# Expert rows counted from the expert's first row, and probabilities multiplied in two pieces

**Profiler page.** The page is one execution under the profiler, slowest core; times in us unless marked ns, Lnnn a source line. Parts: engine busy times, 40 slices in busy tenths (PEclk is TensorE's granted clock), DMA queues, the critical chain, the costliest instruction groups (busy, mean ns, idle before and its releaser), DMA issues.

```text
span 1315.4 us, 35148 instructions
## 1 busy us (share of the span) xinstructions
PE 1225.6 (93%) x8236; PEld 1120.7 (85%) x8237; DVE 1025.5 (78%) x3797; ACT 852.1 (65%) x3147; POOL 675.5 (51%) x1034
## 2 busy tenths in 40 slices
PE   8989999999857999999999899999997489999997
PEld 7979999999746899999988799999986379999996
DVE  4769999999997666666656699999999756666664
ACT  4558888888853666666654688888887244444442
POOL 2413766666763344444453247777777614444444
PEclk8999999999988999999998999999999699999998
DMA  6001222224544344444450012222264224444443
GB/s 193 28 12 46 83 78 66 83 82 146 166 148 124 67 79 77 73 74 76 76 103 9 21 58 79 82 71 78 83 205 145 97 53 80 81 75 77 77 74 52
DMA packets 98214, 110.95 MB, mean 84 GB/s; under 512 B 11825, under 2 KB 88881, under 8 KB 98097
## 3 DMA queue, kind: packets, MB, share of 16 engines
q1 hardware_dynamic: 71504, 73.68, 18.8%
q0 software_dynamic: 26592, 35.93, 15.9%
HBM read 62.05 MB, written 47.51 MB: 83 GB/s over the span
## 4 chain that ended last, share of the span: by engine, by line
PE 66%; DVE 22%; issue 5%; ACT 2%; DMA 2%; POOL 1%; POOLq 1%; DVEq 0%; SPq 0%; PEldq 0%; PEld 0%; ACTq 0%
PE SC L534 10%; PE SC L536 10%; PE SC L535 10%; PE PT L763 5%; DVE PTl L1049 4%; PE YB L534 3%; PE YB L535 3%; PE YB L536 3%; DVE EX L1107 3%; PE MB L536 3%; PE MB L535 3%; PE MB L534 2%; PE PT L655 2%; PE SC L637 2%; DVE nmx L1059 2%
## 5 line engine op out<-in xcount | busy, mean ns | idle before, releaser
L868 ACT ACTIVATE EX<-SC,nmx 128x77 f32<-128x77 f32 x1024 | 319.3, 346 | 57.4 <-DVE nmx L1059 56.1
L868 ACT ACTIVATION_READ_ACCUMULATOR EX<-SC,nmx 128x1 f32 x1024 | 232.5, 228 | 0.0
L534 PE MATMUL YB<-VW,PTh 128*128 128x264 f32 x640 | 191.7, 300 | 2.0 <-DVE PTl L1049 2.0
L1553 POOL DMA_INDIRECT x_between<-yt,spot x71 | 110.4, 1555 | 150.5 <-DMA x_between<-yt,spot 115.3
L1553 POOL DMA_INDIRECT out<-yt,spot x71 | 109.6, 1544 | 151.4 <-DMA out<-yt,spot 84.1
L535 PE MATMUL YB<-VW,PTh 128*128 128x264 f32 x640 | 185.0, 289 | 0.0
L536 PE MATMUL YB<-VW,PTl 128*128 128x264 f32 x640 | 184.6, 288 | 0.0
L1508 POOL DMA_INDIRECT expert_rows_in<-xn,slot x128 | 142.3, 1112 | 51.7 <-issue 49.3
L534 PE MATMUL SC<-A,xTh 128*128 128x462 f32 (+1 forms) x384 | 142.1, 370 | 2.9 <-DVE xTl L1181 2.1
L535 PE MATMUL SC<-A,xTh 128*128 128x462 f32 (+1 forms) x384 | 136.2, 355 | 0.0
L536 PE MATMUL SC<-A,xTl 128*128 128x462 f32 (+1 forms) x384 | 136.1, 354 | 0.0
(11 more groups left out here) (306 smaller groups left out, 3623.0 us busy)
## 6 DMA issues: line engine op xcount, KB each, us to landing
xgt<-expert_rows_in SPq DMA_DIRECT2D x142, 132.0 KB, 2.5
Wraw<-in_up SPq DMA_DIRECT2D x16, 512.0 KB, 4.2
Wraw<-in_dn SPq DMA_DIRECT2D x16, 512.0 KB, 5.2
xin<-in_x SPq DMA_DIRECT2D x32, 128.0 KB, 2.1
xr<-in_x SPq DMA_DIRECT2D x32, 128.0 KB
x_between<-x SPq DMA_DIRECT2D x32, 128.0 KB, 2.2
xin<-x_between SPq DMA_DIRECT2D x32, 128.0 KB, 2.1
xr<-x_between SPq DMA_DIRECT2D x32, 128.0 KB
```

The lines of the kernel that those rows point to most:

```text
L534: mm(ps, hi_w, hi_m, start=first, stop=False)
L868: m = f(EX[:, q, h * NKEY:(h + 1) * NKEY], SC[g][:, k:k + NKEY], ACT.Exp, bias=nmx[:, q, h:h + 1], accum_out=esum[:, q, h:h + 1])
L1553: g.indirect_dma_start(out=x, out_offset=bass.IndirectOffsetOnAxis(ap=spot[:, t.slot(4), :], axis=0), in_=yt[:, t.slot(4), :], in_offset=N ...
```

**Timings so far.**

| what | value |
|---|---|
| time, median of 3 runs | 1319.03 us (1318.14 to 1319.92) |
| the profiled execution's own time | 1317.13 us |
| its span in the profile | 1315.4 us |
| PE, DVE, ACT, POOL busy in the span | 1225.6, 1025.5, 852.1, 675.5 us |
| DVE EX L1107 (`normalize`), 192 instructions | 116.1 us busy |
| chain of waits that ended last, PE and DVE | 66%, 22% of the span |

**Computes.**

```python
x = x + jnp.tanh(g_xattn[0]) * _L0_xattn_ref(_layernorm(x, axis=-1), ctx_768, ...)
x = x + jnp.tanh(g_ffn[0]) * _L0_ffn_ref(_layernorm(x, axis=-1), ...)
x = x + jnp.tanh(g_xattn[1]) * _L1_xattn_ref(_layernorm(x, axis=-1), ctx_768, ...)
x = x + jnp.tanh(g_ffn[1]) * _L1_ffn_ref(_layernorm(x, axis=-1), ...)
...
    # attention, 16 heads, 77 keys per batch, x of (4, 1024, 256)
    probs = jax.nn.softmax(scores, axis=-1)
    out = jnp.einsum('bhsk,bhkd->bhsd', probs, v)
...
    # first layer's router
    scores = jax.nn.sigmoid(xf @ gate_w.T)
    _, sel = jax.lax.top_k(scores + expert_bias, TOP_K)
```

**Change tried.** The running sum `msum` begins, for expert e, at e times 32 instead of 0 (`per_e[:, 2, :]` holds e times CAP). TensorE sums it over 128 rows, so the rank comes with e times CAP already in it, and the reduction over `ohr` writes `slot` directly; the multiply and add that made `slot` is gone. The first table instruction subtracts e times CAP again. TensorE waits once more per step, for the start value. The pieces of `normalize` are heads 0 to 7 and 7 to 16; the second piece adds 2 to its semaphore, and the third, which stood near the end of the step, is gone.

```diff
--- before.py
+++ after.py
@@ -43,7 +43,7 @@
 TPB = S // P
 HEADS = ((0, 6), (6, 12), (12, 16))
 CHUNKS = ((0, 4), (4, 8), (8, NCH))
-PIECES = ((0, 7), (7, 14), (14, 16))
+PIECES = ((0, 7), (7, 16))
 FC = F // P
 WCOL = KC * F
 WROW = KC * F + FC * D
@@ -404,7 +404,7 @@
 
         RA = (12, 7)
         RA0 = (0, RA[0] * NT)
-        RB = (3, 5)
+        RB = (2, 4)
         RB0 = (0, RB[0] * NT)
         TAB = 28
         META = 5
@@ -525,7 +525,7 @@
                 for _ in range(n):
                     mm(SC[0][:], w, m, start=True, stop=True)
 
-            pe.wait_ge(c_set, 3)
+            pe.wait_ge(c_set, 2)
             turn_over(28, idle[:, 0:P], idle[:])
 
             for l in range(LAYERS):
@@ -685,6 +685,7 @@
                         pe.wait_ge(ra_d, t.done(RA0[l], RA[l]))
                         if s.at(-6).exists(NT):
                             pe.wait_ge(rb_d, t.at(-1).done(RB0[l], RB[l], less=RB[l] - 1))
+                        pe.wait_ge(c_set, 3 + l)
                         mm(MB[:, E:2 * E], one_b[:], msum[:, t.slot(2), :], start=True, stop=False)
                         mm(MB[:, E:2 * E], tri[:], sent[:, t.slot(2), :], start=False, stop=True).then_inc(rk_d, 1)
                     turn_probs(0)
@@ -954,7 +955,6 @@
             v = nc.vector
             v.memset(idle[:], 0.0).then_inc(c_set, 1)
             v.memset(neghalf[:], -0.5).then_inc(c_set, 1)
-            v.memset(msum[:, 0, :], 0.0).then_inc(c_set, 1)
 
             def kv_inputs_low(l, which):
 
@@ -1105,7 +1105,7 @@
                             dve.wait_ge(rc_d, r.done(T0))
                         e = EX[:, r.slot(2), a * NKEY:z * NKEY].rearrange("p (h k) -> p h k", k=NKEY)
                         v.tensor_tensor(e, e, rinv[:, r.slot(2), a:z].unsqueeze(2).broadcast_to([P, z - a, NKEY]),
-                                        ALU.mult).then_inc(nrm_d, 1)
+                                        ALU.mult).then_inc(nrm_d, 1 + k)
 
                     if in_y:
                         dve.wait_ge(yc_d, t.done(T0))
@@ -1155,13 +1155,11 @@
                     probs_low(0)
                     if in_b:
                         after_b(1)
-                        v.tensor_reduce(rt[:, qb, TOPK:], ohr[:, qb], AX.X, ALU.add).then_inc(rb_d, 1)
+                        with nc.allow_low_precision(reason="a row number plus zeros"):
+                            v.tensor_reduce(slot[:, tb.slot(4), :], ohr[:, qb], AX.X, ALU.add).then_inc(rb_d, 1)
                     if r.exists(NT):
                         normalize(0)
                     if in_b:
-                        after_b(2)
-                        v.scalar_tensor_tensor(out=slot[:, tb.slot(4), :], in0=meta_b[:, M_E:M_E + TOPK], scalar=float(CAP),
-                                               in1=rt[:, qb, TOPK:], op0=ALU.mult, op1=ALU.add).then_inc(rb_d, 1)
                         if l == 1:
                             dve.wait_ge(gx_d, tb.done())
                             v.reciprocal(ex2[:, qb, 5:6], ex2[:, qb, 4:5]).then_inc(rb_d, 1)
@@ -1171,7 +1169,7 @@
                         wait(dve, scat[ta.slot(4)], ta.at(-4).dmas(4, l * NT // 4, 2))
                         v.tensor_copy(meta_a[:, M_E:M_E + TOPK], i8[:, qa, 0:TOPK]).then_inc(ra_d, 1)
                     if in_b and l == 1:
-                        after_b(4)
+                        after_b(3)
                         v.scalar_tensor_tensor(out=meta_b[:, M_W:M_W + TOPK], in0=ex2[:, qb, 2:4], scalar=ex2[:, qb, 5:6],
                                                in1=tg[:, LAYERS + l:LAYERS + l + 1].broadcast_to([P, TOPK]),
                                                op0=ALU.mult, op1=ALU.mult).then_inc(rb_d, 1)
@@ -1211,8 +1209,6 @@
                         gate(dve, "dve", st1, n.done(T0))
                         wait(dve, zb_d, 2 * n.done(T0, less=2))
                         v.bn_aggr(mv[:, 0, n.slot(2), :], bst[:, 0, n.slot(2), :]).then_inc(ag1, 1)
-                    if r.exists(NT):
-                        normalize(2)
                     if in_a and l == 0:
                         after_a(TOP[l] + 4)
                         v.tensor_tensor(ohw[:, qa], oh[:, qa], sig.unsqueeze(1).broadcast_to(both), ALU.mult).then_inc(ra_d, 1)
@@ -1254,8 +1250,8 @@
                 for q in range(2):
                     v.memset(EX[:, q, HK:HKP], 0.0).then_inc(pad_set, 1)
                 v.memset(xn2[:, :, M_ID + 1:RW], 0.0).then_inc(pad_set, 1)
-                if l == 1:
-                    v.memset(msum[:, 0, :], 0.0).then_inc(c_set, 1)
+                dve.wait_ge(c_ones, 14)
+                v.tensor_scalar(msum[:, 0, :], per_e[:, 2, :], 1.0 / P, None, ALU.mult).then_inc(c_set, 1)
 
                 attention_steps(dve, attention, -1, NT + 5)
 
@@ -1264,7 +1260,7 @@
                     dve.wait_ge(tab_d, TAB * l + k)
 
                 dve.wait_ge(cnt_d, l + 1)
-                v.tensor_copy(nrow[:], XB[:, 0:E]).then_inc(tab_d, 1)
+                v.tensor_tensor(nrow[:], XB[:, 0:E], per_e[:, 2, :], ALU.subtract).then_inc(tab_d, 1)
                 after(1)
                 v.tensor_scalar(ci[:, 0, :], nrow[:], P - 1.0, None, ALU.add).then_inc(tab_d, 1)
                 v.tensor_scalar(per_e[:, 1, :], nrow[:], -float(P), None, ALU.add).then_inc(tab_d, 1)
```

**Effect.** The edit hardly moved the run time (-0.36%).

The changed kernel takes 1313.80 us (median of 20 runs) where the kernel before takes 1318.15 us (20 runs, of which the 1319.03 us above is the median of the first three); the ratio is 0.9964, with a 95% interval of 0.9956 to 0.9973. The traced execution has a span of 1312.7 us against 1315.4.

A forecast was written before the change was run, and what follows sets the result against it. Layer 0's attention steps were taken as bound by VectorE, layer 1's other steps by TensorE. A net 0.10 us a step over some 33 steps gave 3.3 us off, hence 1315.8 us, 8 times in 10 between 1313.0 and 1318.6.

The forecast's parts named there:

- main step: Layer 0's attention steps: VectorE sets the pace, about 0.23 us per step above TensorE's floor, so removed VectorE work shortens them.
- the main term: Attention steps, mostly layer 0's: net 0.10 us a step off VectorE over some 33 steps, 3.3 us in all.
- Layer 0 is paced by VectorE, and every start-to-start distance removed there counts: Layer 0's attention steps: VectorE busy 180.78 of 182.74 us, so 0.10 us less VectorE work shortens each step by that.
- the forecast's sum: VectorE per attention step: slot 0.07 and third piece 0.20 us saved, second piece 0.17 us longer, net 0.10 us.
- About 33 steps gain, among them those with expert weights: Most of layer 0's attention steps and those preparing expert weights gain 0.10 us each, 3.3 us in all.
- In layer 1's other steps TensorE sets the pace and nothing is won: Layer 1's attention steps without expert weights: TensorE busy all 110.14 us of 13 steps, so no gain.
- the way to the other side that was named: TensorE's additional wait and later last maxima cost 0.1 to 0.2 us in 64 steps, near 1323 us; slower chance 0.10.
- the later last maxima: Attention steps: the larger second piece puts the last maxima about 0.1 us later; ScalarE was expected not to be held up.
- The tables and the first memset change by next to nothing: Table instructions and first memset, outside the steps' main work: claimed to change by next to nothing.

**Why the prediction was right in its number and wrong in its main step.**

The forecast was 1315.8 us, 1313.0 to 1318.6 as its range, from some 3.3 us taken off the kernel before's 1319.03, and faster with a chance of 0.57. The time fell by 4.35 us (1318.15 to 1313.80, ratio 0.9964). Direction and range hold; the main term does not. That the number still came out is luck in good part: layer 0's 25 steps, forecast to gain some 2.5 us, lost 1.5, and the steps with expert weights, forecast to gain about 1 us, gained over 4.

**Main cause of the gain.** It is the end of layer 1's attention, six steps in which VectorE and GpSimd also prepare the expert weights: 66.4 us before, 62.7 after. With the change made in layer 1 alone the kernel took 1312.88 us beside 1317.40, the ratio of the whole change (0.9964); made in layer 0 alone, 1317.29 us, no difference that can be measured. Over the five such steps before the last one in each layer, layer 0 gives 1.6 us and layer 1 gives 2.6. VectorE is idle for only 3.5 of the 114.3 us of these ten steps before. It has less work there, about 0.10 us a step by start-to-start distances, and it waits less for GpSimd: adding up by how much its instructions last longer than the lower quartile of the same line and shape in the trace (differences over 0.06 us), the ten steps fall from 16.6 to 14.2 us, 2.4 of the 4.2 us gained. That these waits are the cause inside the steps is read from the traces; no run took GpSimd's weight instructions away. The clearest case is one step of layer 1 of 12.01 us before and 10.67 after: two small instructions were held in it until GpSimd's weight instruction ended, and one of the two holds is gone, because GpSimd's instruction now comes second and waits itself. Both halves of the change do this to about the same degree: with the slot part alone (the slot instruction gone, three pieces kept) these ten steps are 2.5 us shorter, with the pieces alone (two pieces, the slot instruction kept) 2.3 us, with both 4.2.

**"Layer 0 is paced by VectorE, and every start-to-start distance removed there counts": wrong.** This is the step that failed. VectorE is hardly idle there (180.78 of 182.74 us busy; TensorE, with 182.12, no more so), but in each step its second piece of the multiplication is held until GpSimd's addition of the output bias to `xr` has ended, and that waiting is recorded as busy time. GpSimd's chain is released by VectorE's bn_aggr, so a loop through both engines sets the step. In the kernel before the hold was 0.09 us (0.71 us from start to start for the second piece, 0.62 for the first, of equal size) and I had read it as nothing. The third piece came after bn_aggr, outside the loop. The slot instruction came ahead of the hold: without it VectorE waited longer, and with that half of the change alone a step became 0.04 us shorter instead of 0.07. What was moved into the second piece came after the hold, inside the loop, and made that part 0.16 us longer. The steady step went from 8.69 to 8.80 us, and 25 steps lost 1.5 us where I had them win. Two pieces alone made the step 8.85 us, the slot part alone 8.65. With the bias added in 8 of 256 columns only, so that there is no hold, the change took the step from 8.60 to 8.44 us, a gain of 0.16, more than the 0.10 of the forecast's sum.

The rule behind this is in the Trainium skill, SBUF — State Buffer, section "Who interferes with whom": a VectorE instruction with two inputs in SBUF contends with a GpSimd instruction that reads SBUF, and the one that issues first keeps the shared ports to its end. The trace agrees: `sent`, with both inputs in SBUF, is held from 0.15 to 1.54 us, while `PTl`, which takes one input from PSUM, stays between 0.62 and 0.69 us throughout the steps with weights of both layers.

**"About 33 steps gain, among them those with expert weights", 0.10 us each: mis-sized there.** They gained most, 0.3 us a step in layer 0 and 0.5 in layer 1 without the last step, because an instruction's price in one steady step says nothing of how long it is held here. The slot instruction of the kernel before, 0.15 us long in a steady step, took 1.51 us twice in layer 0's steps with weights, and 1.51 and 0.67 in layer 1's. But leaving it out did not end those holds: `sent`, a few instructions on, took 1.52 and 1.53 us in layer 0 and 1.51 and 1.52 in layer 1 with the change, where before it took that long once (1.54). Over the ten steps the excess of the two together is 5.5 us before and after. What fell is the excess of the multiplication's pieces, from 4.4 to 0.7 us; in one step of layer 1 they took 1.85 and 2.02 us before, 0.71 and 0.87 after. Other small instructions took back 1.3 us.

**"In layer 1's other steps TensorE sets the pace and nothing is won": right.** These 25 steps take 211.53 us with and without the change. This also settles the way to the other side that was named: TensorE's extra wait costs nothing that can be seen, and the later last maxima cost nothing here.

**"The tables and the first memset change by next to nothing": nearly right.** The drains from a layer's last tile to its tables are shorter by 0.60 and 0.78 us, since the slot instruction stood in the way of the routing of the last tiles (with the slot part alone they are as short, 6.47 and 5.60 us, with the pieces alone 7.08 and 6.36); about 0.5 us of it was waited again in layer 1, because the tables then wait for GpSimd's last scatters and weight instruction, which came no earlier (from the first table instruction to VectorE's first instruction on an expert tile, `gTl`, it is 13.5 us in the four traces without the slot part in layer 1 and 14.0 in the four with it).

**What adds up, and what stays open.** The sections that moved with the code sum to +1.5 - 1.6 - 0.6 - 2.6 - 1.1 - 0.8 = -5.2 us, with the 0.5 given back -4.7, against -4.35 measured. The -1.1 is layer 1's last step with weights, 9.56 and 9.32 us in the two traces with layer 1 wholly as before, 8.42 or 8.43 in the two with it changed; it goes with TensorE's mean granted clock over its last 6.5 us, 0.56 and 0.59 against 0.74. With either half of the change alone the step also took 8.42 us, and so it did in the kernel before with the bias added in 8 columns only: it does not take the change to get there. In layer 0 the same step is 8.03 and 9.35 us without the change and 9.44 and 8.18 with it, so that there it does not depend on the change. Six traces at 8.41 to 8.43 us and two above speak for a gain that lasts in layer 1; what sets the clock in that step is not shown. Some 0.8 us of the ten steps' 4.2 is in neither the shorter waits nor the 0.10 us a step.

**What to carry to other kernels.**

An engine with no idle time is not yet the one that sets the pace: compare one instruction's duration with that of its twin of equal size in the same step, and if one lasts longer, look for what another engine was running and whose end it shares. Then ask whether the work that is taken away lies inside the loop through both engines or ahead of the hold; work moved from outside it to behind the hold makes the step longer, although the engine has less to do. A price read from one steady step does not hold for stages in which another engine runs long instructions: here an instruction on eight elements went from 0.15 to 1.54 us. And leaving out an instruction that is held need not end the hold: look for the instruction that is held next.

**What the runs showed of the hardware that was not expected.**

- VectorE instructions on 128x8 or 128x2 elements in SBUF took 1.5 us and more when a GpSimd tensor instruction ran: `sent` 0.15 to 1.54 us, ending within 0.04 us of GpSimd's. The record shows it as the instruction's own duration, with no idle time ahead of it.
- The holding works both ways. GpSimd's `xn` on one element took 0.96 us instead of 0.22 beside VectorE's second piece of 0.86 us in layer 1, and its weight instruction 3.03 us instead of 1.57 behind VectorE's.
- At the end of the attention stages TensorE's granted clock fell from 1.00 to 0.50, from 2.4 to 1.2 GHz. In the kernel before, TensorE was idle for 4.69 us around the start of layer 1's last step with weights; the clock fell 0.9 us before it worked again and stayed at 0.50 for some 7 us. In the changed kernel it was idle for 3.48 us; the clock fell 1.0 us after it had begun to work again and stayed at 0.50 for some 3 us.
